# Weight items split on ScalarE and VectorE in two stages, and the count scatters spread anew over four

**Profiler page.** How to read it: one execution, slowest core, us unless ns; L and a number is a source line. 1 busy time by engine, 2 the same in 40 slices (tenths; PEclk the granted TensorE clock), 3 DMA queues, 4 the chain that set the end, 5 groups by cost and what they waited for, 6 DMA issues and landing times. The chain is left out here.

```text
span 2687.7 us, 32173 instructions
## 1 busy us (share of the span) xinstructions
PE 2187.9 (81%) x12453; PEld 1938.9 (72%) x12453; DVE 1087.2 (40%) x1466; ACT 544.2 (20%) x878; POOL 1268.4 (47%) x724
## 2 busy tenths in 40 slices
PE   3799979679485355599999999998598985699997
PEld 3799878569485354599976666664498985689897
DVE  6577748531213884511124555555513104111111
ACT  3222223310100101200023343433201012122221
POOL 2077778441453336656548888888223200111121
PEclk9899989889787577699999999998799975899999
DMA  4755556588652011243137777777622139487963
GB/s 147 301 118 108 99 152 155 61 138 111 112 99 42 1 46 29 70 115 76 26 120 228 239 232 230 236 226 232 214 94 88 64 118 359 140 280 260 318 210 55
DMA packets 251220, 399.91 MB, mean 149 GB/s; under 512 B 145608, under 2 KB 169951, under 8 KB 244707
## 3 DMA queue, kind: packets, MB, share of 16 engines
q1 hardware_dynamic: 69932, 251.62, 26.6%
q0 software_dynamic: 148512, 58.56, 14.7%
q10 hardware_dynamic: 32662, 88.19, 11.4%
HBM read 248.06 MB, written 149.54 MB: 148 GB/s over the span
## 5 line engine op out<-in xcount | busy, mean ns | idle before, releaser
L76 PE MATMUL ps<-rh,wh 128*128 128x418 f32 x1344 | 503.8, 375 | 133.3 <-DVE rl L1340 75.9
L77 PE MATMUL ps<-rl,wh 128*128 128x418 f32 x1344 | 481.4, 358 | 0.0
L78 PE MATMUL ps<-rh,wl 128*128 128x418 f32 x1344 | 480.4, 357 | 0.0
L218 POOL DMA_INDIRECT cnt_flat<-edge_counts x160 | 324.3, 2027 | 232.2 <-DMA cnt_flat<-edge_counts 196.8
L210 POOL DMA_INDIRECT w_flat<-edge_weights x160 | 332.9, 2081 | 204.7 <-DMA w_flat<-edge_weights 120.7
L76 PEld LDWEIGHTS ps<-rh,wh 128*128 128x128 f32 x1344 | 259.3, 193 | 188.0 <-issue 120.3
L76 PE MATMUL ps<-wh,rh 128*128 128x256 f32 x1280 | 365.1, 285 | 27.7 <-POOL rl L450 10.4
L77 PE MATMUL ps<-wl,rh 128*128 128x256 f32 x1280 | 363.4, 284 | 0.0
L78 PE MATMUL ps<-wh,rl 128*128 128x256 f32 x1280 | 363.2, 284 | 0.0
L77 PEld LDWEIGHTS ps<-rl,wh 128*128 128x128 f32 x1344 | 260.7, 194 | 7.1 <-issue 3.6
L76 PEld LDWEIGHTS ps<-wh,rh 128*128 128x128 f32 x1280 | 244.2, 191 | 29.5 <-issue 20.3
(11 more groups left out here) (328 smaller groups left out, 3482.7 us busy)
## 6 DMA issues: line engine op xcount, KB each, us to landing
raw<-moe SPq DMA_DIRECT2D x64, 512.0 KB, 5.2
moe_hi<-wh SPq DMA_DIRECT2D x64, 512.0 KB, 2.6
moe_lo<-wl SPq DMA_DIRECT2D x64, 512.0 KB, 4.1
expert_high<-moe_hi SPq DMA_DIRECT2D x16, 1376.0 KB, 14.8
expert_low<-moe_lo SPq DMA_DIRECT2D x16, 1376.0 KB, 18.7
w_flat<-small_rows POOLq DMA_DIRECT2D x4, 4096.0 KB, 26.7
raw<-w_flat POOLq DMA_DIRECT2D x24, 512.0 KB, 5.6
expert_high<-moe_hi SPq DMA_DIRECT2D x8, 1536.0 KB, 24.9
```

The lines of the kernel that those rows point to most:

```text
L76: pe.matmul(out, lh, rh, start=first, stop=False)
L77: pe.matmul(out, lh, rl, start=False, stop=False)
L78: return pe.matmul(out, ll, rh, start=False, stop=last)
L218: pool.indirect_dma_start(out=cnt_flat[:, :], out_offset=bass.IndirectOffsetOnAxis(ap=self.c_index[:, t:t + 1], axis=0), in_=self.count[:, ...
```

**Old kernel.**

| | us |
|---|---|
| time, median of 3 runs (2679.45 to 2680.95) | 2679.74 |
| the profiled execution: its own time | 2689.53 |
| its span in the trace | 2687.7 |
| TensorE busy with matmuls | 2187.9 (81%) |
| VectorE busy | 1087.2 (40%) |
| ScalarE busy | 544.2 (20%) |
| GpSimd busy | 1268.4 (47%) |

**Reference program.**

```python
# layer 0: a sparse weight, one value an edge, as a dense 1024 x 1024 matrix
W = jnp.zeros((OUTDIM, INDIM), dtype=nnz_weight.dtype).at[row, col].add(nnz_weight)
x = x + xn @ W.T + bias + mix(xn)          # mix: linear attention
x = x + ffn(layernorm(x))                  # ffn: int8 quantised product
xn = layernorm(x)
# layer 1: graph convolution over the same 20000 edges and self loops
h = jnp.einsum('nd,od->no', xn, W) + b
deg = jnp.zeros((num_nodes,), dtype=h.dtype).at[row].add(1.0)
msg = (deg ** -0.5)[row] * (deg ** -0.5)[col] * h[col]
x = x + jax.ops.segment_sum(msg, row, num_segments=num_nodes) + mix1(xn)  # feature attention
x = x + moe(layernorm(x))
```

**Modification.** Three things. In the sparse product and in the graph-row product ("vh") the items from the third (fifth) on are rounded on ScalarE and subtracted on VectorE, between its evictions; GpSimd only sums the partial matrices in the one, and splits only the first four items in the other. In "vh" the loops of VectorE and ScalarE are unrolled. The list of the scatters' places is changed: "sparse" 16 to 6, "ffn8" 24 to 32, "vh" 48 to 58, all of them at one place behind the normalisation and the fourth item, and "fa" 72 to 64, none beside each pair's ninth piece.

```diff
             cast, pool_cast = sem(name + "_item_cast"), sem(name + "_item_rounded")
+            completed = sem(name + "_items_completed")
             parts_in = [sem(f"{name}_item_parts{s}") for s in range(2)]
...
                             pool.wait_ge(parts_in[n % 2], 16 * (n // 2) * len(parts))
+                            pool.sem_inc(completed, 1)
...
                             for m in (n, n + 1):
-                                if n:
-                                    if m == n:
-                                        complete((n, n + 1), item_parts)
-                                    halve(m, m + 1, m - 1)
+                                if n and m == n:
+                                    complete((n, n + 1), item_parts)
                                 beside(pool, m)
...
                     def _(act):
+                        def round_items():
+                            for n in range(2, count):
+                                act.wait_ge(completed, n - 1)
+                                act.wait_ge(used, n + 1)
+                                act.copy(wh[:, n % SLOTS, :], raw[:, n % 2, :]).then_inc(cast, 1)
                         def load_x():
...
                             load_x()
+                        if item_parts:
+                            round_items()
                         if not split_here:
...
-                    if split_here:
+                    if item_parts:
+                        split_item(2)
+                        split_item(3)
+                        for n in range(count):
+                            evict(n // 4, n % 4)
+                            if n % 2 and n + 3 < count:
+                                split_item(n + 3)
+                                split_item(n + 4)
+                    elif split_here:
                         with dve.Fori(0, count // 4) as i:
...
             h_out = [sem(f"{name}_h_stored{s}") for s in range(2)]
+            cast, pool_cast = sem(name + "_item_cast"), sem(name + "_high_half")
             hbuf = tmp[:, :, :].rearrange("p a b -> p (a b)")[:, 0:2560].rearrange("p (j f) -> p j f", j=TT)
...
                 def _(pool):
-                    stream_split(pool, name, 16, ITEM, raw_in, split, tiles, lambda i, q: i * 20 + (q // 2) * 10 + 10, 4,
-                                 before=before, then=then, beside=lambda n: beside(pool, n))
+                    carried["next"] = 2
+                    pool.sem_inc(split, LEAD)
+                    for n in range(SLOTS):
+                        if n == SLOTS - 1:
+                            for stage in before:
+                                stage.run("gpsimd", pool)
+                        pool.wait_ge(raw_in[n % 2], 16 * (n // 2 + 1))
+                        pool.tensor_copy(wh[:, n, :], raw[:, n % 2, :]).then_inc(pool_cast, 1)
+                        pool.wait_ge(pool_cast, n + 1)
+                        pool.tensor_tensor(wl[:, n, :], raw[:, n % 2, :], wh[:, n, :].bitcast(F32), ALU.subtract).then_inc(split, 1)
+                    beside(pool, 0)
...
                     dve.wait_ge(bias_in, 16)
-                    with dve.Fori(0, 2) as i:
-                        for half in range(2):
-                            dve.wait_ge(h_out[half], i * 64 + 16)
-                            brow = biases[:, ds(i * 2 + half, 1), :].rearrange("p a f -> p (a f)")
-                            for j in range(TT):
-                                dve.wait_ge(tiles, (i * 2 + half) * TT + j + 1 + 2 * TT)
-                                dve.tensor_tensor(hbufs[half][:, j, :], ps[:, TILE_BANKS[(TT * half + j) % 4], 0:256], brow,
-                                                  ALU.add).then_inc(freed, 1)
-                            dve.wait_ge(freed, (i * 2 + half) * TT + TT + 4)
-                            dve.sem_inc(h_ready, 1)
+                    def split_item(h, at):
+                        if at in (1, 4) and 1 <= h:
+                            n = 2 * h + 2 + (at > 1)
+                            dve.wait_ge(cast, n - SLOTS + 1)
+                            dve.tensor_tensor(wl[:, n % SLOTS, :], raw[:, n % 2, :], wh[:, n % SLOTS, :].bitcast(F32),
+                                              ALU.subtract).then_inc(split, 1)
+                    for g in range(4):
+                        dve.wait_ge(h_out[g % 2], 64 * (g // 2) + 16)
+                        for j in range(TT):
+                            dve.wait_ge(tiles, g * TT + j + 1 + 2 * TT)
+                            dve.tensor_tensor(hbufs[g % 2][:, j, :], ps[:, TILE_BANKS[(TT * g + j) % 4], 0:256], biases[:, g, :],
+                                              ALU.add).then_inc(freed, 1)
+                            split_item(g, j)
+                        dve.wait_ge(freed, g * TT + TT + 4)
+                        dve.sem_inc(h_ready, 1)
                     dve.wait_ge(x_out, 16)
                     dve.memset(v4[:, :, :, HD:VW], 1.0)
-                    with dve.Fori(0, 2) as i:
-                        for half in range(2):
-                            brow = biases[:, ds(i * 2 + half + 4, 1), :].rearrange("p a (h f) -> p (a h) f", h=4)
-                            for j in range(TT):
-                                dve.wait_ge(tiles, (i * 2 + half + 4) * TT + j + 1 + 2 * TT)
-                                dve.tensor_tensor(v4[:, j, ds((i * 2 + half) * 4, 4), 0:HD],
-                                                  ps[:, TILE_BANKS[(TT * half + j) % 4], 0:256].rearrange("p (h f) -> p h f", h=4),
-                                                  brow, ALU.add).then_inc(freed, 1)
+                    for g in range(4, KT):
+                        brow = biases[:, g, :].rearrange("p (h f) -> p h f", h=4)
+                        for j in range(TT):
+                            dve.wait_ge(tiles, g * TT + j + 1 + 2 * TT)
+                            dve.tensor_tensor(v4[:, j, 4 * (g - 4):4 * (g - 4) + 4, 0:HD],
+                                              ps[:, TILE_BANKS[(TT * g + j) % 4], 0:256].rearrange("p (h f) -> p h f", h=4),
+                                              brow, ALU.add).then_inc(freed, 1)
+                            split_item(g, j)
...
                     act.dma_start(x2_s, x_t).then_inc(x_out, 16)
-                    with act.Fori(0, 2) as i:
-                        for half in range(2):
-                            g = i * 2 + half
-                            act.wait_ge(h_ready, g + 1)
+                    for h in range(KT):
+                        for n in (2 * h + 2, 2 * h + 3) if h else ():
+                            act.wait_ge(raw_in[n % 2], 16 * (n // 2 + 1))
+                            act.wait_ge(tiles, TT * h + 2 * TT)
+                            act.copy(wh[:, n % SLOTS, :], raw[:, n % 2, :]).then_inc(cast, 1)
+                        if h < 4:
+                            act.wait_ge(h_ready, h + 1)
                             for u in range(2):
                                 for part in range(2):
-                                    act.dma_start(h_s[ds(g * 4 + 2 * u + part, 1)].rearrange("a p (k f) -> (a p) k f", k=5),
-                                                  hbufs[half][:, 5 * part:5 * part + 5, P * u:P * u + P])\
-                                       .then_inc(h_out[half], 16)
+                                    act.dma_start(h_s[4 * h + 2 * u + part].rearrange("p (k f) -> p k f", k=5),
+                                                  hbufs[h % 2][:, 5 * part:5 * part + 5, P * u:P * u + P])\
+                                       .then_inc(h_out[h % 2], 16)
                     for half in range(2):
...
         held = {}
-        COUNT_SHARES = {"sparse": [2] * 8, "ffn8": [16] + [1] * 8, "vh": [3] * 16, "fa": [1] * 72}
+        COUNT_SHARES = {"sparse": [0, 0, 0, 2, 0, 2, 0, 2], "ffn8": [16] + [2] * 8, "vh": [58], "fa": ([1] * 8 + [0]) * 8}
...
             first = sum(sum(COUNT_SHARES[earlier]) for earlier in itertools.takewhile(lambda stage: stage != name, COUNT_SHARES))
```

**After the run.** The kernel needs nearly the same time, 0.47% more.

The changed kernel takes 2692.9 us (median of 10 runs, 2688.38 to 2701.43) against 2679.86 us (10 runs, 2676.16 to 2682.33) of the kernel before, measured beside it. The ratio is 1.0047, with a 95% interval of 1.0035 to 1.0059: slower by 0.47%, about 13 us.

A forecast was written before the change was run, and what follows sets the result against it. It took the sparse product to be bound by waiting for summed weight items and the graph-row product by TensorE from its second group on. Terms -31 + 8 + 20 - 5 = -8 us gave 2672 us, between 2657 and 2689.

The forecast's parts named there:

- The graph-row product moves the next stage back by about 20 us.: Graph-row product: 58 chained scatters, one every 3.97 us, last issued near 1374 us; feature attention moves back about 20 us.
- The sparse product gives back 31 us, as three pairs at 30 us instead of 40.5: Sparse product: splits on ScalarE and VectorE and six scatters make a pair some 30 us; three pairs save about 31 us.
- GpSimd has gaps for most of the second scatters in the quantised product, but not for the last two rows: about 8 us: Quantised product: a second scatter behind each of eight rows fits GpSimd's gaps except for the last two; about 8 us more.
- Fewer scatters shorten the feature attention's tail by perhaps 5 us: Feature attention: 64 scatters instead of 72; TensorE hardly waits for GpSimd, so only the tail shortens, perhaps 5 us.
- The forecast's way to the other side: Sparse pair stays at 36 us as VectorE holds evictions behind splits; 14 us gain against 28 us; near 2692 us; slower: 0.19.

**Why the prediction was wrong.**

The forecast was 2672 us, faster by 8 us; measured were 13 us more than before. The main cause of the slowdown is that the 58 scatters of the graph-row product, put in one chain behind the normalisation, last longer than TensorE's work in that stage, and that the barrier at its end waits for them: TensorE stands still for 37.2 us instead of 3.6 us. With 50 scatters there, the other eight in the feature attention and all else equal, the gap was 5.7 us, the stage 31.7 us shorter and the kernel about 1.26% (34 us) faster than with 58.

- "The graph-row product moves the next stage back by about 20 us." This step failed; its mechanism held and its size did not. The stretch became 35.6 us longer, for two reasons that can be separated. The pace was taken from a single interval of 3.97 us. Over the whole chain it was 4.17 us: 4.41 us in the first twenty, with the DMA engines busy for 0.35 of their time, and 4.04 us in the rest, at 0.21 (that the traffic is the reason is not shown). The trace of before had sixteen scatters in a row in the quantised product, with a mean of 4.11 us. Fifty-six intervals at 4.17 us put the last scatter near 1386 us in the time of the kernel before, where the forecast had 1374. And the forecast took 1374 - 1358.0 = 16 us, the issue of the last scatter against TensorE's start in the next stage, and called it about 20. That leaves 4 us for what lies between such an issue and TensorE's start, where the changed kernel has 7.3 us (1353.04 to 1360.36 us): the scatter's own 2 us, the barrier, a load. 1386.4 + 7.3 - 1358.0 = 35.7 us.
- "The sparse product gives back 31 us, as three pairs at 30 us instead of 40.5": 36.1 us, a near hit that is in part luck. Only two intervals between gathers lie in the stage; they fell from 40.3 and 40.5 us to 27.5 and 28.7, together 24.6 us. Another 9.6 us came from four scatters that had stood ahead of the first gather, which the sum did not name, and 2.0 us from the end of the stage. The stage has next to no more to give: TensorE is busy for 111.35 of its 113.4 us. With the splits moved and the scatters left as before the stage gained 6 us, and taking the ten scatters out as well gave the other 30. The other order was not run. An estimate for it: the two scatters behind the first item of a pair took 5.3 us before (780.38 to 785.72 us), so those of two pairs and the four ahead of the first gather (9.6 us) make some 20 us. Either way more than half of the gain was borrowed from the stages that got the scatters.
- "GpSimd has gaps for most of the second scatters in the quantised product, but not for the last two rows: about 8 us": 13.4 us, of which 10.2 us went when the second scatter was taken out again. The rows without gaps cost 8.4 us, as forecast; the other 5.0 us came up in the rows that have them. The gaps were there, but the step looked at GpSimd alone. With its two row operations pushed together, VectorE's short operations were stretched from 11.4 to 16.6 us over six rows. The Trainium skill, "SBUF — State Buffer", "SBUF: two separate sides", says that GpSimd and certain operations of VectorE exclude each other at a shared pair of ports, and that whichever starts first holds the pair for its whole instruction. The trace agrees in part: VectorE's 0.29 us operation took 3.95 us and ended within 0.1 us of GpSimd's, though its record starts 0.23 us ahead of GpSimd's.
- "Fewer scatters shorten the feature attention's tail by perhaps 5 us": 0.4 us. In all five traces, with 64 or 72 scatters, it took 531.1 to 532.1 us. GpSimd was done earlier, and then waited 24.8 us instead of 17.7 us for the first load of the stage that follows: it had not been what ended the stage.
- The forecast's way to the other side gave 2692 us, close to the time measured, but that is luck, for its reason was not there: VectorE does hold evictions back behind splits that wait, but a pair costs 27.5 to 28.7 us and not 36. With the splits moved and the scatters left as before a pair did cost 36 to 38 us, and there TensorE was held by such an eviction three times, for 4.1 to 4.5 us; in the changed kernel this came to 0.4 us in all.

The sum of the terms as measured is -36.1 + 13.4 + 35.6 - 0.4 = +12.5 us, where the forecast had -8. Of the 20.5 us between them 15.6 are the graph-row term.

**What to carry to other kernels.**

Work that is moved off one stage's critical path lands on another's: for a chain of dependent transfers, count the room in the stage that receives it as its length less the barrier's own path, and take the pace from the mean of many intervals, not from one. Where the chain had 48 scatters it was hidden, with 50 it was some 2 us too long, with 58 it cost over 30 us: past the room each further one costs its full 4 us. When an engine seems to have gaps, look at what its neighbour does in them. Here the stage that had room for 72 scatters at no cost was the one from which eight were taken.

**What the runs showed of the hardware.**

- An indirect accumulating DMA of 125 values that waits for the one before it takes 4.0 to 4.4 us in these traces, of which GpSimd's row shows 2.0 us; the one issued with a store of 5 MB under way (16.9 us from issue to landing) kept the next waiting until 17.4 us after it. The Trainium skill, "DMA: Bandwidth & Descriptors", "Anatomy of one DMA — SWDGE (gpsimd) path", gives about 2.0 us as the fixed cost of one DMA issued from GpSimd. Issued in a chain they cost twice that here. An estimate by the page's 2.0 us puts the last of the 58 near 1232 us, some 90 us ahead of TensorE's end, and so well hidden; the measurement decides.
- A VectorE operation of 0.29 us can last 3.95 us beside one GpSimd operation on whole rows.
- The start of the sparse product, behind the chain of weight scatters, varied between 691.8 and 708.9 us over five executions. One profiled execution of each kernel can't settle a difference of 10 us unless it is read by stages.
